# Graph layer on one core: edge sums by segments of eight tiles, with a 128-node one-hot as the stationary operand

## The chip, the cores and the metric

The kernel runs on one core of a Trainium2 chip. The metric is the device time of one execution in microseconds (us); lower is better. Times before are given as the median of three runs, and the profile is of one further execution.

The core has a matrix engine (PE; its weight loads are listed apart, as PEld), a vector engine (DVE), a scalar engine (ACT), a general engine (POOL, which here also issues the indirect gathers), and a queue engine (SP) that issues DMAs. Every engine runs its own instructions strictly in order and waits on semaphores.

## What is computed

There are 1250 nodes with 512 features and 21250 edges, sorted by destination. A first layer (normalise, relational products, sum over edges) makes a new `x`. The second layer, which the change touches, is this:

```python
h = relu(layernorm(x))
edge_feat = concat([h[src], h[dst], edge_attr])     # 512 + 512 + 64
m = mish(mish(edge_feat @ W1 + b1) @ W2 + b2)       # one message of 512 per edge
agg = segment_sum(m, dst, 1250)
u = mish(concat([h, agg]) @ W3 + b3)
x = x + layernorm(h + u @ W4 + b4) * gamma + beta
```

## The kernel before

Edges are cut into 168 tiles of 128 (`T`), and four tiles make one of 42 groups (`TG`, `GROUPS`). The kernel has four stages, one after the other, with all engines meeting between them: `layer0_stages`, `node_products` (what depends on a node alone, stored to memory for the gathers), `edge_mlp` (messages and their sums) and `node_mlp` (the two last products). Products of full precision are made of three products of rounded (fp32r) high and low parts.

`edge_mlp` is a software pipeline written out by hand: each engine has a function `step(i, d, j)`, and one step handles different phases of different groups. With d as the number of the step, the work of a step is this.

- **POOL** (`pool_program`): `rows_of_edges` waits until the product of `times(U1, X, ...)` of two groups earlier is done (semaphore `hid`), because that product reads the buffer `X[:, d % 2]`, and then issues four indirect gathers (line 1306), one for each tile, of the rows that belong to the source nodes. `left_sides` then makes fp32r parts of the edge attributes (lines 1335, 1336, 1338). A POOL step runs about three steps ahead of the other engines' step number.
- **DVE** (`dve_program`, in this order): `lo_part(d,1)`; `preactivation(d+2,0)`, which waits for all four gathers of its group; `preactivation(d+2,1)`; `window_rows(d+3)`, four small comparisons, SBUF to SBUF (line 1171); `preactivation(d+2,2)`; `times(U2,X2)` of group d-2, whose result is the message; `preactivation(d+2,3)`; `lo_part(d,2)`; `second_preactivation(d,0)`; `sum_up(d-2,0)`; `times(U1,X)` of group d+1; `lo_part(d,3)`; `second_preactivation(d,1)`; `sum_up(d-2,1)`; and so on. Both `times` are line 1187, 128x2048.
- **PE** (`pe_program`): per step 4 `edge_products` (2 matmuls each), 4 times `transposes`, 4 times `hidden_products` (12 matmuls of 512 columns each) and 4 times `sum_products`.
- **ACT** (`act_program`): sigmoid, arctan and sine of both hidden layers, and four `hi_part` copies (line 1122).
- **SP**: edge attributes, destination numbers and the windows of node rows.

The edge sum before, of one tile, takes the message as the stationary operand, 128 features by 128 edges, four times (line 1033), and a one-hot of the 16 nodes that the tile can reach as the moving operand. The 64 columns that come out are added to `aggt` at a start that DVE reads from `dst_row` into a register (`sum_up`, line 1212). DVE makes the one-hots of 16 columns (`one_hots`, line 1207). Where tiles are too wide for 16 nodes, a flag `wide` selects general loops; this input does not select them.

In `node_mlp` the residual `x1` lies in SBUF throughout, and POOL adds `beta` to it (`x1 + rows`, line 1610) tile by tile, between the parts that it makes for the products.

Of the kernel before, what the change touches and what calls it, by code (L numbers as in the profile page):

```python
# [45 lines left out]
BR = ED  # L46
ROWS = 8
# [26 lines left out]
def gnn_kernel(nc, x, src_t, dst_t, dst_e, etype, norm_t, edge_attr, bases, w_comp, h_bias, w1, b1,  # L74
# [8 lines left out]
    h0_v = h0_rows.rearrange(by_tile, p=NP)  # L83
    xa_v = xa_rows.rearrange(by_tile, p=NP)
    xb_v = xb_parts[0:N, :, :].rearrange("(t p) h f -> p t h f", p=NP)

    with ExitStack() as whole:
# [20 lines left out]
        x1 = sbuf(whole, "x1", [NP, NT, D])  # L108
# [23 lines left out]
        with ExitStack() as st:  # L132
            h1 = sbuf(st, "h1", [NP, NT, D])
            h1t = sbuf(st, "h1t", [P, KC, N])
            aggt = sbuf(st, "aggt", [P, KC, NPAD])
            with ExitStack() as edge_st:
# [7 lines left out]
                edge_weights = (w2_hi, w2_lo, wc_hi, wx, b2b)  # L144
                with ExitStack() as st2:
                    node_products(nc, st2, sbuf, psum, sem, x1, h1, h1t, aggt, edge_weights, ident,
                                  w1, b1, w2, b2, xa_v, xb_v, xb_parts)
                with ExitStack() as st2:
                    edge_mlp(nc, st2, sbuf, psum, sem, aggt, edge_weights, xa_rows, xb_parts,
                             edge_attr, src_idx, dst_idx, dst_e, dst_row, dst_rel, win_node, iota, ident, wide)  # L150
            with ExitStack() as st2:
                node_mlp(nc, st2, sbuf, psum, sem, x1, h1, h1t, aggt, ident, w3, b3, w4, b4, gamma,
                         beta, out_v)


def layer0_stages(nc, st, sbuf, psum, sem, G, first_parts, x1, src_idx, dst_idx, dst_row, dst_rel,
# [64 lines left out]
    norm_in = sem(st, "norm_in")  # L221
# [24 lines left out]
    w_s = sem(st, "w_s")  # L246
    w_mm = sem(st, "w_mm")
    w_add = sem(st, "w_add")
    w_node = sem(st, "w_node")
    pe_turns = sem(st, "l0_pe_turns")  # L250
    zero_at = sem(st, "zero_at")
# [57 lines left out]
    with nc.Block() as block:  # L309
# [27 lines left out]
        def _(eng):  # L337
# [25 lines left out]
            with eng.Else():  # L363
                gathers(eng, w_mm, WINDOWS)
# [7 lines left out]
        def _(eng):  # L372
# [5 lines left out]
            eng.dma_start(norm_sb, norm_t).then_inc(norm_in, 16)  # L378
# [3 lines left out]
            eng.wait_ge(zero_at, 1)  # L382
# [34 lines left out]
        def _(eng):  # L417
# [38 lines left out]
            with eng.Else():  # L456
                carry = carrier(eng, pe_turns)
                with eng.Fori(0, T // ROWS, 1) as i:
                    for q in range(ROWS):
                        eng.wait_ge(rows_in[q], 16 * i + 16)  # L460
                        carry()
                        with eng.Fori(0, WINDOWS, 1) as w:
                            n = (ROWS * i + q) * WINDOWS + w
                            eng.wait_ge(w_s, n + 1)
                            eng.wait_ge(w_add, n + 1)
                            products(eng, q, 0).then_inc(w_mm, 1)
                eng.wait_ge(w_mm, T * WINDOWS)
# [16 lines left out]
        def _(eng):  # L484
# [54 lines left out]
            eng.memset(zero[:, :], 0.0).then_inc(zero_at, 1)  # L539
# [19 lines left out]
            eng.wait_ge(wc_in, 16 * QT)  # L559
# [36 lines left out]
            eng.wait_ge(norm_in, 16)  # L596
# [39 lines left out]
            with eng.Else():  # L636
                eng.wait_ge(coef_at, 3 * COEFS)
                eng.wait_ge(g_zero, ZEROS)
                eng.sem_inc(w_add, 1)
                with eng.Fori(0, T // ROWS, 1) as i:  # L640
                    for q in range(ROWS):
                        t = ROWS * i + q
                        eng.wait_ge(w_add, t * WINDOWS + 1)
                        eng.tensor_copy(node[:, :], dst_idx[:, bass.ds(t, 1)]).then_inc(w_node, 1)
                        with eng.Fori(0, WINDOWS, 1) as w:
                            n = t * WINDOWS + w
                            eng.wait_ge(w_node, n + t + 1)
                            build_s(eng, t, q, node[:, :]).then_inc(w_s, 1)
                            eng.wait_ge(w_s, n + 1)
                            eng.tensor_scalar(node[:, :], node[:, :], -float(WN), None, ALU.add)\  # L650
                                .then_inc(w_node, 1)
                            eng.wait_ge(w_mm, n + 1)
                            add_to_g(eng, w * WN, 0).then_inc(w_add, 1)
                eng.wait_ge(w_add, T * WINDOWS + 1)
# [26 lines left out]
def node_products(nc, st, sbuf, psum, sem, x1, h1, h1t, aggt, edge_weights, ident, w1, b1, w2, b2,  # L681
                  xa_v, xb_v, xb_parts):
# [4 lines left out]
    w2_hi, w2_lo, wc_hi, wx, b2b = edge_weights  # L687
# [19 lines left out]
    ps = psum(st, "ab_ps", [P, 4, D])  # L707
    w1_in = [sem(st, f"w1_in{a}") for a in range(2)]
# [21 lines left out]
    with nc.Block() as block:  # L730
        @block.sync
        def _(eng):
# [10 lines left out]
            for half in range(2):  # L743
                eng.dma_start(rawc[half * ED:(half + 1) * ED, :], w1[2 * D:2 * D + ED, :])\
                    .then_inc(edge_in, 16)
            eng.wait_ge(pad_at, 2)
# [9 lines left out]
            eng.wait_ge(pad_out, 16)  # L756
# [4 lines left out]
        def _(eng):  # L761
# [52 lines left out]
            for t in range(NT):  # L814
# [5 lines left out]

                if t == 4:
# [8 lines left out]
        @block.gpsimd  # L830
        def _(eng):
            eng.memset(aggt[:, :, :].rearrange("p c n -> p (c n)"), 0.0)
# [35 lines left out]
        def _(eng):  # L868
# [9 lines left out]
            for t in range(NT):  # L878
# [5 lines left out]
                for a in range(2):  # L884
# [8 lines left out]
                    mm.then_inc(ab_mm, 1)  # L893


def edge_mlp(nc, st, sbuf, psum, sem, aggt, edge_weights, xa_rows, xb_parts, edge_attr, src_idx,
             dst_idx, dst_e, dst_row, dst_rel, win_node, iota, ident, wide):
# [12 lines left out]
    w2_hi, w2_lo, wc_hi, wx, b2b = edge_weights  # L910
    GF = TG * D
    X = sbuf(st, "X", [P, 2, GF])
    XB = sbuf(st, "XB", [P, 2, D])
    U1 = sbuf(st, "U1", [P, 2, GF])
    X2 = sbuf(st, "X2", [P, 2, GF])
    U2 = sbuf(st, "U2", [P, 2, GF])
# [6 lines left out]
    one = sbuf(st, "one", [P, 2, TG, WN])  # L923
# [34 lines left out]
    sum_at = sem(st, "sum_at")  # L958
    g_one = sem(st, "g_one")
    g_mm = sem(st, "g_mm")  # L960
    g_at = sem(st, "g_at")
# [763 lines left out]
```

## Time and profile before

| what | value |
|---|---|
| median of three runs (lowest, highest) | 1523.96 us (1523.03, 1525.76) |
| the profiled execution's own time | 1523.84 us |
| span of its records | 1522.1 us |
| stage `edge_mlp` within the span | about 575 to 1385 us |
| stage `node_mlp` within the span | about 1388 to 1522 us |
| DMA | 154.40 MB, mean 101 GB/s |

The span is what the records cover, from the first to the last; 1.7 us of the execution's own time lie around it. In a timeline each row gives the start of an instruction (or of some merged ones, with their number), its duration, its engine, line, operation and tiles, and in brackets how long the engine stood idle before it and what ended that. Matmuls and DVE instructions overlap the next one a little, so the distance from start to start is the price of one in a row of them, and the duration is slightly more.

### The profile page before, as it was taken

How to read it: one execution, taken by the hardware profiler on the slowest of the kernel's cores; microseconds unless marked ns; L12 is line 12 of the kernel's file. 1: busy time of each engine (PE TensorE's matmuls, PEld its weight loads, DVE VectorE, ACT ScalarE, POOL GpSimd, SP SyncE). 2: the span in 40 equal slices, each digit the busy share in tenths (PEclk: the TensorE clock that was granted, in tenths of full speed). 3: DMA queues.
4: the chain of work that ended last, by engine and by line, in shares of the span. 5: the costliest groups of instructions: out<-in, count | busy, mean ns of one | idle time of the engine just before them, and what ended most of it. 6: DMA issues, size and time to landing. Idle time of an engine off the chain costs nothing. (4 is left out here: it accounts for less than half of the span.)

```text
span 1522.1 us, 23572 instructions
## 1 busy us (share of the span) xinstructions
PE 1371.9 (90%) x7408; PEld 1148.3 (75%) x7408; DVE 1008.7 (66%) x1851; ACT 878.8 (58%) x777; POOL 496.3 (33%) x517
## 2 busy tenths in 40 slices
PE   4888888999998794899999999999999999995994
PEld 2777776777776572788888888888888888884773
DVE  7777776444444763677777777777777777752346
ACT  8100000333332323788888888888888888883551
POOL 2677775310000005333333333333333333202520
PEclk9999999999999795999999999999999999995997
DMA  5677775222221545333333333323333323203002
GB/s 147 184 206 206 205 219 171 63 79 73 77 77 49 166 127 152 95 88 94 86 88 89 96 93 97 86 86 89 86 93 87 88 86 92 55 1 111 0 1 67
DMA packets 65612, 154.40 MB, mean 101 GB/s; under 512 B 12874, under 2 KB 13426, under 8 KB 65562
## 3 DMA queue, kind: packets, MB, share of 16 engines
q0 software_dynamic: 26880, 88.10, 20.3%
q1 hardware_dynamic: 37586, 64.50, 14.8%
q10 hardware_dynamic: 1096, 1.20, 0.3%
q8 instruction: 23, 0.38, 0.1%
q14 instruction: 27, 0.22, 0.0%
HBM read 140.89 MB, written 12.87 MB: 101 GB/s over the span
## 5 line engine op out<-in xcount | busy, mean ns | idle before, releaser
L1306 POOL DMA_INDIRECT X<-xa_rows,src_idx x168 | 162.1, 965 | 543.0 <-DVE U L1187 424.2
L1026 PE MATMUL pz<-w_hi,h_hi 128*128 128x512 f32 x672 | 272.2, 405 | 0.0
L1026 PE MATMUL pz<-w_hi,h_lo 128*128 128x512 f32 x672 | 263.5, 392 | 0.0
L1026 PE MATMUL pz<-w_lo,h_hi 128*128 128x512 f32 x672 | 262.6, 391 | 0.0
L411 ACT ACTIVATE wb_hi<-coef 128x512 fp32r<-128x512 f32 x64 | 40.5, 633 | 355.2 <-PEq L468 210.2
L292 PE MATMUL l_ps<-S,rows 128*128 128x128 f32 x1344 | 186.3, 286 | 31.1 <-DMA rows<-h_rows,src_idx 15.9
L292 PEld LDWEIGHTS l_ps<-S,rows 128*128 128x128 f32 x1344 | 163.8, 194 | 53.5 <-issue 43.5
L1187 DVE TENSOR_TENSOR U<-U,X 128x2048 f32<-128x2048 f32 x84 | 191.8, 2284 | 6.9 <-ACT U L1115 6.2
L1033 PEld LDWEIGHTS pg<-one,U 128*128 128x128 f32 x1344 | 173.8, 198 | 17.1 <-DVE U L1187 6.5
L286 POOL DMA_INDIRECT rows<-h_rows,src_idx x168 | 163.1, 971 | 58.3 <-PE l_ps L292 32.5
L1033 PE MATMUL pg<-one,U 128*128 128x16 f32 x1344 | 164.8, 260 | 6.3 <-DVE U L1187 6.3
L1115 ACT ACTIVATE U<-U,quarter 128x2048 f32<-128x2048 f32 x84 | 168.4, 2005 | 0.5
L1192 DVE TENSOR_TENSOR h_lo<-pt,h_hi 128x512 fp32r<-128x512 f32 x168 | 115.8, 689 | 77.2 <-ACT h_hi L1122 56.5
L1200 DVE TENSOR_TENSOR X<-pz,b2b 128x512 f32<-128x512 f32 x168 | 115.0, 685 | 76.1 <-PE pz L1026 75.5
L1111 ACT ACTIVATE U<-U 128x2048 f32<-128x2048 f32 x84 | 159.7, 1902 | 0.1
L1122 ACT ACTIVATE h_hi<-pt 128x512 fp32r<-128x512 f32 x168 | 98.7, 587 | 98.8 <-PE pz L1026 52.2
L306 DVE TENSOR_TENSOR G<-G,l_ps 128x512 f32 x168 | 115.4, 687 | 58.4 <-PE l_ps L292 50.9
L1026 PEld LDWEIGHTS pz<-w_hi,h_lo 128*128 128x128 f32 x672 | 126.3, 188 | 29.3
L1026 PEld LDWEIGHTS pz<-w_lo,h_hi 128*128 128x128 f32 x672 | 126.9, 189 | 24.9
L1026 PEld LDWEIGHTS pz<-w_hi,h_hi 128*128 128x128 f32 x672 | 126.7, 189 | 24.9 <-DVE h_lo L1192 0.4
L479 PE MATMUL l_ps<-wb_hi,g_hi 128*125 128x512 f32 x320 | 128.4, 401 | 4.4 <-DVE g_lo L664 3.5
L661 DVE TENSOR_TENSOR wb_lo<-coef,wb_hi 128x512 fp32r<-128x512 f32 x64 | 45.6, 713 | 123.3 <-ACT wb_hi L411 123.3
(165 smaller groups left out, 2349.1 us busy)
## 6 DMA issues: line engine op xcount, KB each, us to landing
coef<-in_bases SPq DMA_DIRECT2D x64, 256.0 KB, 2.6
ea<-in_edge_attr SPq DMA_DIRECT2D x84, 128.0 KB, 2.7
wx<-xb_parts SPq DMA_DIRECT2D x168, 64.0 KB, 1.8
xb_parts<-parts_b SPq DMA_DIRECT2D x10, 448.0 KB
rows<-h_rows,src_idx POOLq DMA_INDIRECT x168, 3.7
dst_b<-in_dst_e SPq DMA_DIRECT2D x42, 64.0 KB, 2.4
X<-xa_rows,src_idx POOLq DMA_INDIRECT x168, 3.7
x<-in_x SPq DMA_DIRECT2D x5, 448.0 KB
```

Source lines behind the costliest of these rows:

```text
L286: eng.indirect_dma_start(rows[:, q, :], None, h0_rows, bass.IndirectOffsetOnAxis(ap=src_idx[:, t:t + 1], axis=0))\
L292: mm = eng.matmul(ps[:, bank, c * NB * WN:(c + 1) * NB * WN], rows[:, q, c * P:(c + 1) * P], S[:, q, :, :].rearrange("p b n -> p (b n)"), ...
L306: return eng.tensor_tensor(window, window, ps[:, bank, :].rearrange("p (m n) -> p m n", n=WN), ALU.add)
L479: mm = eng.matmul(b_ps[0:NP, k, :], a[:, s, cols], w[:, s, :], start=(m == 0 and n == 0), stop=(m == pieces - 1 and n == 2))
L1026: mm = eng.matmul(pz2[:, k % 2, :], part[:, k % 2, c * P:(c + 1) * P], w[:, c, :], start=(n == 0), stop=(n == 3 * KC - 1))
L1033: mm = eng.matmul(pg[:, k % 2, c * WN:(c + 1) * WN], U2[:, s, k * D + c * P:k * D + (c + 1) * P], one[:, s, k, :], start=True, stop=True)
L1111: eng.activation(u[:, d % 2, :], u[:, d % 2, :], ACT.Arctan).then_inc(done, 1)
L1115: eng.activation(u[:, d % 2, :], u[:, d % 2, :], ACT.Sin, bias=quarter[:, :], scale=-2.0)\
L1187: eng.tensor_tensor(u[:, d % 2, :], u[:, d % 2, :], z[:, d % 2, :], ALU.mult)\
L1192: eng.tensor_tensor(h_lo[:, k % 2, :], pt[:, k % 2, :], h_hi[:, k % 2, :].bitcast(F32), ALU.subtract).then_inc(lo_at, 1)
L1200: eng.tensor_tensor(X2[:, d % 2, k * D:(k + 1) * D], pz2[:, k % 2, :], b2b[:, :], ALU.add)\
L1306: eng.indirect_dma_start(X[:, s, k * D:(k + 1) * D], None, xa_rows, bass.IndirectOffsetOnAxis(ap=src_idx[:, t:t + 1], axis=0))\
```

## The change

- A one-hot now covers 128 nodes and is the stationary operand (`one`, fp32r). The messages move, 512 columns in a high part `u_hi` and a low part `u_lo`: two matmuls for a tile in place of four weight loads and four narrow products.
- DVE makes the one-hot of each tile (`one_hot`, 128x128) and the high part (`message_high`, a copy of 128x512 from SBUF to SBUF). Both stand where `sum_up` and `one_hots` stood; the first pair is just ahead of `times(U1,X)`.
- POOL makes the low part (`message_low`, a subtraction of 128x512, SBUF to SBUF), four for each group, behind `left_sides`.
- Eight tiles (a segment) accumulate in one PSUM bank. Every second step ACT copies it out (`segment_out`, first thing in its step), PE turns it back by four transposes (`segment_back`), and DVE adds 128x512 into `aggt` (`segment_add`). Segment j starts at node 60 j - 32, so no register is read.
- The sums run one step later (group d-3), the drain of the pipeline is two steps longer, and the loop begins a step later.
- For room, the buffer of `x1` holds `U2` during `edge_mlp`: `node_products` stores `x1` to memory (10 DMAs on SP), `node_mlp` loads it back (10 DMAs on SP, ahead of W4), and POOL's ten additions of `beta` move behind all its other work.
- `node_products` computes on DVE whether all segments fit (7 small operations behind tile 1, 3 behind tile 3, one transpose on PE) and joins the result to the flag.
- Semaphores of the general loops are merged; that path isn't taken.

On PE:

```diff
-        def sum_products(i, d, k):
...
-                window_products(d % 2, k).then_inc(sum_mm, 1)
+        def sum_products(i, d, k):
...
+            eng.wait_ge(one_at, t + 1)
+            eng.wait_ge(u_lo_at, t + 1)
+            if first:
+                wait(eng, seg_sb, segment(i, d))
+            eng.matmul(pg[:, 0, :], one[:, k, :], u_hi[:, k, :], start=first, stop=False)
+            eng.matmul(pg[:, 0, :], one[:, k, :], u_lo[:, k, :], start=False, stop=last)\
+                .then_inc(sum_mm, 1)
...
             if there(j, 0):
                 hidden_products(i, d, 1)
-            if there(j, -2):
-                sum_products(i, d - 2, 0)
-                sum_products(i, d - 2, 1)
+            if there(j, -4) and d % 2 == 1:
+                segment_back(i, d - 4)
+            if there(j, -3):
+                sum_products(i, d - 3, 0)
+                sum_products(i, d - 3, 1)
```

On ACT:

```diff
         def sigmoid_2(i, d):
...
-            wait(eng, sum_mm, tile(i, d - 1, 0))
+            wait(eng, u_lo_at, tile(i, d - 1, 0))
...
+        def segment_out(i, d):
+            eng.wait_ge(sum_mm, tile(i, d, TG))
+            wait(eng, seg_t, segment(i, d))
+            eng.activation(SG[:, :], pg[:, 0, :], ACT.Identity).then_inc(seg_sb, 1)
...
         def step(i, d, j):
+            if there(j, -4) and d % 2 == 1:
+                segment_out(i, d - 4)
             if there(j, -2):
                 arc(U2, i, d - 2, sig2, arc2)
```

On DVE:

```diff
+        def one_hot(i, d, k):
+            t = tile(i, d, k)
+            wait(eng, sum_mm, tile(i, d - 1, k) + 1)
+            eng.tensor_scalar(one[:, k, :], iota_e[:, :], seg_rel[:, bass.ds(t, 1)], None,
+                              ALU.is_equal).then_inc(one_at, 1)
+
+        def message_high(i, d, k):
+            wait(eng, sum_mm, tile(i, d - 1, k) + 1)
+            eng.wait_ge(msg, grp(i, d) + 1)
+            eng.tensor_copy(u_hi[:, k, :], U2[:, d % 2, k * D:(k + 1) * D]).then_inc(u_hi_at, 1)
...
                 second_preactivation(i, d, 0)
             if there(j, -2):
-                sum_up(i, d - 2, 0)
+                one_hot(i, d - 2, 0)
+                message_high(i, d - 2, 0)
             if there(j, 1):
                 times(U1, X, i, d + 1, sin1, hid)
...
+            if there(j, -4) and d % 2 == 1:
+                segment_add(i, d - 4)
```

On POOL:

```diff
+        def message_low(i, d, k):
+            t = tile(i, d, k)
+            eng.wait_ge(u_hi_at, t + 1)
+            eng.tensor_tensor(u_lo[:, k, :], U2[:, d % 2, k * D:(k + 1) * D],
+                              u_hi[:, k, :].bitcast(F32), ALU.subtract).then_inc(u_lo_at, 1)
+
         def step(i, d):
             rows_of_edges(i, d)
             left_sides(i, d + 1)
+            if d >= 5 and not general:
+                for k in range(TG):
+                    message_low(i, d - 5, k)
```

## Rows read from the trace of the kernel before

**Rows 1.** Page part 1, and busy times by window: PE, PEld, DVE, ACT, POOL, clock.

```profile
PE 1371.9 (90%) x7408; PEld 1148.3 (75%) x7408; DVE 1008.7 (66%) x1851; ACT 878.8 (58%) x777; POOL 496.3 (33%) x517
900.00:1000.00 100.00, 100.00 (x576) 86.07 (x575) 79.50 (x141) 88.70 (x67) 32.58 (x36) 1.00 0.31 87
520.00:530.00 10.00, 10.00 (x48) 8.04 (x47) 6.79 (x12) 5.49 (x8) 0.00 (x0) 1.00 0.40 121
```

**Rows 2.** Timeline of PE, one step of the edge stage.

```profile
900.46 0.48 PE L1026 MATMUL pz<-w_hi,h_hi 128*128 128x512 f32 x1
...
903.09 0.39 PE L1026 MATMUL pz<-w_hi,h_lo 128*128 128x512 f32 x1
903.32 1.85 PE L1033 MATMUL pg<-one,U 128*128 128x16 f32 x16
905.02 0.48 PE L1004 MATMUL pz<-wc_hi,ea_hl 128*128 128x512 f32 x1
...
917.37 0.60 PE L1016 MATMUL pt<-ident,U 128*128 128x128 f32 x4
...
918.64 0.48 PE L1026 MATMUL pz<-w_hi,h_hi 128*128 128x512 f32 x1
```

**Rows 3.** Timeline of DVE, one step, to the next step's first preactivation.

```profile
916.07 1.28 DVE L1183 TENSOR_TENSOR X<-X,pz 128x512 f32<-128x512 f32 x2
917.38 0.86 DVE L1171 TENSOR_SCALAR ea_n<-dst_b,win_node 32x128 fp32r<-32x128 int32 x4
...
918.88 2.29 DVE L1187 TENSOR_TENSOR U<-U,X 128x2048 f32<-128x2048 f32 x1
...
922.28 0.68 DVE L1200 TENSOR_TENSOR X<-pz,b2b 128x512 f32<-128x512 f32 x1
922.88 0.21 DVE L1212 TENSOR_TENSOR aggt<-aggt,pg 128x64 f32 x1
923.00 2.28 DVE L1187 TENSOR_TENSOR U<-U,X 128x2048 f32<-128x2048 f32 x1
...
933.86 1.27 DVE L1183 TENSOR_TENSOR X<-X,pz 128x512 f32<-128x512 f32 x2
```

**Rows 4.** Timeline of POOL, the same step: first and fourth gather, last attribute part.

```profile
926.04 0.98 POOL L1306 DMA_INDIRECT X<-xa_rows,src_idx  x1 [11.12 <-DVE U L1187]
...
929.85 0.96 POOL L1306 DMA_INDIRECT X<-xa_rows,src_idx  x1 [0.30 <-issue]
...
932.07 1.28 POOL L1338 TENSOR_TENSOR ea_hl<-ea,ea_n 64x512 fp32r<-64x512 f32 x1
```

**Rows 5.** Timeline of DVE near the stage's start, where preactivations waited for gathers.

```profile
615.98 2.29 DVE L1187 TENSOR_TENSOR U<-U,X 128x2048 f32<-128x2048 f32 x1 [1.21 <-ACT U L1115]
...
626.52 1.28 DVE L1183 TENSOR_TENSOR X<-X,pz 128x512 f32<-128x512 f32 x2 [2.17 <-DMA X<-xa_rows,src_idx]
```

**Rows 6.** Window comparisons against a POOL subtraction: timelines, and line 1171's durations (min/median/max).

```profile
596.47 1.28 POOL L1338 TENSOR_TENSOR ea_hl<-ea,ea_n 64x512 fp32r<-64x512 f32 x1
596.90 1.51 DVE L1171 TENSOR_SCALAR ea_n<-dst_b,win_node 32x128 fp32r<-32x128 int32 x4
L1171 DVE TENSOR_SCALAR ea_n<-dst_b,win_node x168: 266/272/925, 578.5 to 1300.7; 32x128 fp32r<-32x128 int32 x168
```

**Rows 7.** DVE subtractions alone and beside ten POOL additions in a row (layer 0).

```profile
290.48 0.81 DVE L664 TENSOR_TENSOR g_lo<-G,g_hi 128x625 fp32r<-128x625 f32 x1
294.57 1.90 DVE L664 TENSOR_TENSOR g_lo<-G,g_hi 128x625 fp32r<-128x625 f32 x1
L369 POOL TENSOR_TENSOR x<-x,bias x10: 1305/1751/1872, 292.8 to 308.2; 125x512 f32<-125x512 f32 x10
```

**Rows 8.** Groups by line and form: a cast within SBUF, an ACT copy from PSUM.

```profile
L810 DVE CAST pad_b<-rows_b 16x1024 fp32r<-16x1024 f32 x1 | 0.7, 681 | 0.0
L1122 ACT ACTIVATE h_hi<-pt 128x512 fp32r<-128x512 f32 x161 | 94.6, 587 | 95.7 <-PE pz L1026 50.5 <-PE pt L1016 45.2
```

**Rows 9.** Timeline of PE at the end of the edge stage: the last group's sums.

```profile
1378.10 7.01 PE L1033 MATMUL pg<-one,U 128*128 128x16 f32 x32 [3.27 <-DVE U L1187]
```

More of the change, by code:

```diff
@@ L46 @@
 BR = ED
+SEG = 2 * TG
+SEG_STEP = 60
+SEG_PAD = 32
+AGG = SEG_STEP * (T // SEG - 1) + P
+AGG_WINDOWS = -(-N // P)
 ROWS = 8
@@ L745, in _ @@
                     .then_inc(edge_in, 16)
+            for t in range(0, NT, 2):
+                for own in NP_CUTS:
+                    eng.dma_start(x1_v[own, t:t + 2, :], x1[own, t:t + 2, :]).then_inc(pad_out, 16)
             eng.wait_ge(pad_at, 2)
@@ L1029, in hidden_products, with turn_back, segment_back, window_sums @@
             mm.then_inc(z2_mm, 1)
-        def window_products(s, k):
-            for c in range(KC):
-                mm = eng.matmul(pg[:, k % 2, c * WN:(c + 1) * WN], U2[:, s, k * D + c * P:k * D + (c + 1) * P],
-                                one[:, s, k, :], start=True, stop=True)
-            return mm
-        def sum_products(i, d, k):
+        def sum_products(i, d, k):
+            t = tile(i, d, k)
+            first = grp(0, d) % 2 == 0 and k == 0
+            last = grp(0, d) % 2 == 1 and k == TG - 1
+            eng.wait_ge(one_at, t + 1)
[5 more added lines that the diff above has]
+                .then_inc(sum_mm, 1)
+        def turn_back(done):
+            for c in range(KC):
+                mm = eng.transpose(pg[:, 1, c * P:(c + 1) * P], SG[:, c * P:(c + 1) * P], ident[:, :])
+            mm.then_inc(done, 1)
+        def segment_back(i, d):
+            eng.wait_ge(seg_sb, segment(i, d) + 1)
+            wait(eng, seg_at, segment(i, d))
+            turn_back(seg_t)
+        def window_sums(i, d, k):
             if k == 0:
@@ L1092, in step @@
                 transposes(i, d + 1, 3)
-        steps(eng, plain_step if general else step, -3, GROUPS + 1)
+        steps(eng, plain_step if general else step, -3, GROUPS + 3)
     def act_program(eng, general):
@@ L1155, in step @@
                 hi_part(i, d + 1, 0)
-        steps(eng, plain_step if general else step, -2, GROUPS + 1)
+        steps(eng, plain_step if general else step, -2, GROUPS + 3)
     def dve_program(eng, general):
-        starts = [eng.alloc_register(f"l1_start{general}{k}") for k in range(TG)]
         eng.memset(quarter[:, :], HALF_PI).then_inc(quarter_at, 1)
@@ L1249, in plain_step @@
                 for k in range(TG):
-                    sum_up(i, d, k)
+                    window_adds(i, d, k)
         def step(i, d, j):
-            if there(j, -2):
-                eng.reg_load(starts, dst_row[0:1, bass.ds(tile(i, d - 2, 0), TG)])
             if there(j, 0):
@@ L1288, in step @@
             if there(j, -2):
-                sum_up(i, d - 2, 2)
-                sum_up(i, d - 2, 3)
-        eng.sem_inc(g_at if general else sum_at, 1 if general else 2)
-        steps(eng, plain_step if general else step, -4, GROUPS + 1)
+                one_hot(i, d - 2, 3)
+                message_high(i, d - 2, 3)
+            if there(j, -4) and d % 2 == 1:
+                segment_add(i, d - 4)
+        if general:
+            eng.sem_inc(seg_at, 1)
+        steps(eng, plain_step if general else step, -4, GROUPS + 3)
     def pool_program(eng, general):
-        carry = carrier(eng, pool_turns)
         xb_rows = xb_parts.rearrange("n h f -> n (h f)")
@@ L1350, in pool_program @@
         rows_of_edges(0, GROUPS - 1)
+        if not general:
+            for d in range(GROUPS - 6, GROUPS):
+                for k in range(TG):
+                    message_low(0, d, k)
     def branch(eng, program):
@@ L1443, in node_mlp @@
     in_lo_at = sem(st, "in_lo_at")
-    rows_in = [sem(st, f"rows5_in{n}") for n in range(4)]
+    rows_in = sem(st, "rows5_in")
     eps_at = sem(st, "eps2_at")
@@ L1488, in _ @@
                     .then_inc(w3_in[c], 16)
+            for t in range(0, NT, 2):
+                for own in NP_CUTS:
+                    eng.dma_start(x1[own, t:t + 2, :], x1_v[own, t:t + 2, :]).then_inc(x1_back, 16)
             eng.wait_ge(w_lo_at, 2)
```

245 lines of the change are left out of this document (146 added, 99 removed).

## The prediction

> **What bounds the kernel now.** I read the page's shares first, then the busy time by windows. Over the span PE is busy for 90%, and in the steady edge stage it never stops, at the upper level of its clock (2.4 GHz), while ACT rests 11% of the time, DVE 20% and POOL 67% [rows 1]. So PE sets the step of 18.18 us (900.46 to 918.64 [rows 2]), and cheaper sums on PE look like a gain. The second question is how near the next limit lies. For that I read the timelines of DVE and POOL in one step, and find a loop that does not pass through PE. The product `times(U1)` frees a buffer; POOL issues four gathers into it; the next step's first preactivation waits for all four; and from there DVE has to work down its list to the next `times(U1)`. Its parts: `times(U1)` starts at 923.00, the first gather at 926.04, the fourth at 929.85, and the preactivation at 933.86 [rows 3, 4]: 10.86 us at most. Where preactivations really waited for gathers, the same way took 10.54 us (615.98 to 626.52 [rows 5]). I take 10.7. The rest, preactivation to `times(U1)`, is 6.93 us (916.07 to 923.00 [rows 3]). Together that is 17.6 us: only 0.6 us below PE's step. Whatever PE saves beyond 0.6 us a step cannot be had, and all that is put on DVE between the two comes on top.
>
> **PE.** Removed per step: four tiles' sums, 1.70 us for two (903.32 to 905.02 [rows 2]), so 3.40. Added: eight matmuls of 512 columns at 0.23 (903.09 to 903.32), so 1.84, and four transposes every second step, 0.60 at most [rows 2], so 0.30. PE needs 1.26 us less, 16.9 a step. Over 42 groups this would be 53 us.
>
> **DVE, between preactivation and `times(U1)`.** Removed: one `sum_up`, 0.12 us (922.88 to 923.00 [rows 3]). Added ahead of `times(U1)`: one one-hot and one high part. The one-hot is nearest to the window comparisons, four in 0.86 us, so 0.2 [rows 3]. For the copy of 512 elements within SBUF the nearest row is a cast of 1024 within SBUF in 0.68 us [rows 8], so 0.33; the upper bound is an ordinary 512-element instruction, 0.60 from start to start (922.28 to 922.88 [rows 3]). So +0.41, up to 0.68: 7.34 us, and the loop becomes 18.04. The other three pairs, and `segment_add`, lie behind `times(U1)`, in the 10.7 us for which DVE waits for the gathers anyway; if that cover were gone they would cost about 2 us a step.
>
> **POOL's low parts, and what they collide with.** Four subtractions of 128x512 follow `left_sides`. One such addition alone takes 1.3 us [rows 7], 5.2 a step; POOL is busy for a third of the time [rows 1], so by its own load they are hidden. But look when they run. `left_sides` ends 10.35 us after `times(U1)` (923.00 to 932.07 + 1.28 [rows 3, 4]). The next preactivation starts at 10.7. So the low parts run from just before it until 5 us behind it. In these 5 us DVE has the two preactivations (one operand from PSUM), and then the four `window_rows`, which read and write SBUF. Once before, a POOL subtraction met them: the four took 1.51 us in place of 0.86, and the first of them 0.925 in place of 0.272; it sat until the subtraction was about over [rows 3, 6]. With ten POOL additions in a row, a DVE subtraction within SBUF took 1.90 us in place of 0.81, and the additions' median was 1.75 in place of 1.31 [rows 7]: they take turns, one instruction each. So I expect the first comparison to wait for the second low part (ready at 1.3 us, free at 2.25), and the three others to come one by one behind the next two low parts. Low parts: -0.25, 1.0, then 2.45 and 3.9 with a comparison of 0.2 between, until 5.15; the last comparison ends at about 5.6, instead of 2.2. That is +3.4 us on the loop: 7.34 + 3.4 + 10.7 = 21.44 us a step. Bounds: nothing, if comparisons and low parts pass each other; +1.5, if the first waits 0.95, the other three follow it at once, and `times(U2)` then waits 0.6 for the third low part; +3.4. I take the last, because ten POOL instructions in a row are the nearest case.
>
> The Trainium skill, "SBUF — State Buffer", section "Who interferes with whom", states this as a rule: the pair of ports that DVE and GpSimd share is an exclusive lock, held for a whole instruction, and a DVE instruction with two SBUF inputs, or a copy, cast or `tensor_scalar` in a two-port mode, contends for it. By that rule the trace agrees, and the end "nothing" would fall away.
>
> **ACT, and the wait that is added there.** `segment_out` stands first in ACT's step and waits for the last sum of the step before; arctan, and the high part that the next low part and preactivation wait for, are queued behind it. The copy itself is at most 0.59 us every second step [rows 8], and ACT rests 2.0 us a step (11.3% of 18.18 [rows 1]). The wait is covered as long as DVE waits for gathers; at a step of 21 us PE is done with the sums early enough, and I cost it at nothing. `sigmoid_2` now waits for the low parts, which end 5 us behind the preactivation, well before it.
>
> **The ends.** Low parts run in POOL's steps 5 to 40, so 36 steps carry the loop's price: 36 x (21.44 - 18.18) = 117 us. At the stage's end the last group's sums, 7.01 us [rows 9], become four low parts of 1.3, two matmuls, copy, transposes and addition: even, within 5 us. In `node_products` the small DVE operations and the stores of `x1` lie beside PE, which is full there [rows 1]; 1 us. In `node_mlp` the load of `x1` stands ahead of W4's on SP, and ten POOL additions of 1.3 [rows 7] move behind all else, beside DVE's last work: between 0 and 13 us; I take 3, since only the few DVE instructions of that stretch that touch them can wait. Together +4. Merged semaphores, the register load that falls away and the loop's later start change instructions that nothing waits for here.
>
> Sum: 1523.84 (the profiled execution, span 1522.1 plus 1.7 around it, 0.1 below the median) + 117 + 4 = 1645 us.
>
> **Rivals.**
> - Partly blocked: comparisons wait once, not four times. +1.5 a step is 54 us, 1582 us. For it speaks that short DVE instructions follow each other in 0.2 us [rows 3]; against it the ten additions [rows 7]. Chance 0.24.
> - Nothing collides: the loop through the gathers alone, 18.04, a step like before: -5 + 4, 1523 us, and with the bounds of copy and gather 1513 to 1538. The single stretched comparison [rows 6] speaks against it. Chance 0.20.
> - Faster: PE stays the bound. It decides where the loop through the gathers is under 16.9 us, for which gathers would have to land 1.1 us earlier. Then -53 + 4, 1475 us. For it: PE never rests [rows 1]. Against it: the waits on gathers [rows 5]. Chance 0.10.
> - Dearer: the high parts also hold up POOL while it issues gathers, two copies of 0.33 us within the 3.8 us of four issues [rows 4, 8]: +0.66 a step, 24 us more, 1669 us. Nothing in the trace shows it. Chance 0.08. The same page of the Trainium skill, section "SBUF: two separate sides", says so: while DVE runs a copy in a two-port mode, GpSimd cannot write descriptors. No row of the kernel before has such a copy beside a gather.
>
> **How the numbers follow.** The forecast has 0.38, between 1619 (each of three low parts lets go 0.2 us early in 36 steps, 22 us, and ends that cost nothing) and 1670 (the dearer copy, 0.27 x 36 = 10, and 15 more at the ends). The dearer rival with the same bounds reaches 1694. A measurement of this kernel tells 0.2%, 3 us, from no change. Slower by more: 0.38 + 0.24 + 0.08 and 0.08 of the third case, 0.78. Within: 0.06. Faster: 0.10 + 0.06, 0.16. The range goes from 1514 to 1690; it leaves out the faster rival, a little of the third case and the last of what lies above.
>
> **What would show it.** In the profile after: line by line, the comparisons of `window_rows` at a mean near 1 us, not 0.27; POOL's low parts right against them in the timeline; DVE's first preactivation released by the gathers' DMA in most steps; PE idle for some 4 us a step, waiting for `lo_part` and `times(U1)`. If the comparisons stay at 0.27 us, the step is near 18 us and the forecast is wrong; if PE has no idle time, the loop through the gathers was misread.

## The result, and the profile after

The changed kernel takes 1646.38 us, the median of four runs (1643.43 to 1647.38); the kernel before, run beside it, takes 1523.49 us (four runs, 1521.86 to 1525.76). The ratio is 1.0802, its 95% interval 1.0782 to 1.0822: slower by 8%, and 1.4 us above the 1645 us that were predicted. The profiled execution after took 1647.38 us, with a span of 1645.6; the span grew by 123.5 us.

The busy times after, from the page, and from one window of the steady edge stage (PE, PEld, DVE, ACT, POOL, PE's granted clock), stand against [rows 1]:

```profile
PE 1374.4 (84%) x6485; PEld 1088.5 (66%) x6485; DVE 1185.8 (72%) x1882; ACT 889.6 (54%) x798; POOL 721.0 (44%) x687
800.00:1000.00 200.00, 174.49 (x780) 137.17 (x781) 174.83 (x253) 150.30 (x118) 109.11 (x105) 0.95 0.27 78
```

PE was busy all the time in the steady stage; now it rests for 25.5 of 200 us, and no engine is full. That is the picture of a loop through several engines, each waiting in turn. Here is one turn of it: DVE's timeline from one `times(U1)` to the next (some rows left out). `U2` now lies in the buffer of `x1`, and the rows call it `x`.

```profile
970.15 2.28 DVE L1271 TENSOR_TENSOR U<-U,X 128x2048 f32<-128x2048 f32 x1
...
978.16 0.62 DVE L1290 TENSOR_SCALAR one<-iota_e,seg_rel 128x128 fp32r<-128x128 f32 x1
978.70 0.83 DVE L1296 CAST u_hi<-x 128x512 fp32r<-128x512 f32 x1
...
980.79 1.29 DVE L1267 TENSOR_TENSOR X<-X,pz 128x512 f32<-128x512 f32 x2
982.11 3.84 DVE L1255 TENSOR_SCALAR ea_n<-dst_b,win_node 32x128 fp32r<-32x128 int32 x4
...
986.59 2.28 DVE L1271 TENSOR_TENSOR x<-x,X 128x2048 f32<-128x2048 f32 x1
...
990.58 0.28 DVE L1290 TENSOR_SCALAR one<-iota_e,seg_rel 128x128 fp32r<-128x128 f32 x1
990.78 0.42 DVE L1296 CAST u_hi<-x 128x512 fp32r<-128x512 f32 x1
991.11 2.28 DVE L1271 TENSOR_TENSOR U<-U,X 128x2048 f32<-128x2048 f32 x1
```

And POOL's timeline of the same turn: first and fourth gather, the three attribute parts, the four low parts.

```profile
973.18 1.10 POOL L1396 DMA_INDIRECT X<-xa_rows,src_idx  x1 [8.68 <-DVE U L1271]
...
977.11 0.96 POOL L1396 DMA_INDIRECT X<-xa_rows,src_idx  x1 [0.30 <-issue]
978.07 0.62 POOL L1424 CAST ea_hl<-ea 128x512 fp32r<-128x512 f32 x1
978.63 0.61 POOL L1425 CAST ea_n<-ea 64x512 fp32r<-64x512 f32 x1
979.32 1.36 POOL L1427 TENSOR_TENSOR ea_hl<-ea,ea_n 64x512 fp32r<-64x512 f32 x1
980.65 5.02 POOL L1433 TENSOR_TENSOR u_lo<-x,u_hi 128x512 fp32r<-128x512 f32 x4
```

The four comparisons of `window_rows` (line 1255) took 3.84 us, where they took 0.86 in [rows 3]. A timeline merges neighbours into one row; asked for in short windows it shows the single instructions, DVE's first, POOL's behind them:

```profile
982.11 1.14 DVE L1255 TENSOR_SCALAR ea_n<-dst_b,win_node 32x128 fp32r<-32x128 int32 x1
983.18 1.32 DVE L1255 TENSOR_SCALAR ea_n<-dst_b,win_node 32x128 fp32r<-32x128 int32 x1
984.42 1.33 DVE L1255 TENSOR_SCALAR ea_n<-dst_b,win_node 32x128 fp32r<-32x128 int32 x1
985.68 0.27 DVE L1255 TENSOR_SCALAR ea_n<-dst_b,win_node 32x128 fp32r<-32x128 int32 x1
...
981.88 1.29 POOL L1433 TENSOR_TENSOR u_lo<-x,u_hi 128x512 fp32r<-128x512 f32 x1
983.12 1.29 POOL L1433 TENSOR_TENSOR u_lo<-x,u_hi 128x512 fp32r<-128x512 f32 x1
984.37 1.30 POOL L1433 TENSOR_TENSOR u_lo<-x,u_hi 128x512 fp32r<-128x512 f32 x1
```

One comparison ends as each low part ends (983.25 against 983.17, 984.50 against 984.41, 985.75 against 985.67), and the fourth runs alone, in 0.27 us, when POOL is done. I measured this in all 36 steps that have low parts: the last comparison ends 0.28 to 0.67 us after the last low part, in every one of them, although the first one begins anywhere from 1.31 to 4.77 us behind the start of the low parts. So the low parts' end sets when DVE goes on, whenever the comparisons began. The line's durations (min/median/max) over those steps, against 266/272/925 in [rows 6]:

```profile
L1255 DVE TENSOR_SCALAR ea_n<-dst_b,win_node x144: 270/520/1380, 664.0 to 1410.3; 32x128 fp32r<-32x128 int32 x144
```

The 123.5 us by stage, each worked out from the same event in both traces: 1.4 up to the first comparison of the edge stage (578.53 to 579.88), and 0.2 from there to the first of the next events. 109.6 in the 36 steps from the preactivation at 662.64 to the last at 1428.49 (before 661.07 to 1317.33), 3.04 a step. 4.4 from there to the first load of `node_mlp` (71.15 to 75.54). 8.0 in `node_mlp` (133.58 to 141.57).

`node_mlp` is the stage whose growth I had under-priced. SP's queue there, and ACT's first use of W4:

```profile
1504.03 2.64 SPq L1592 DMA_DIRECT2D raw<-in_w  x4
1506.71 7.71 SPq L1596 DMA_DIRECT2D x<-x_rows  x10
1514.93 0.40 SPq L1598 DMA_DIRECT2D raw<-in_w  x1
...
1530.46 1.92 ACT L1677 ACTIVATE w_hi<-raw 128x2048 fp32r<-128x2048 f32 x1 [8.09 <-DMA raw<-in_w]
```

Before, the same two instructions, with no reload of `x1` ahead of them:

```profile
1398.36 0.37 SPq L1490 DMA_DIRECT2D raw<-in_w  x1
...
1407.07 1.90 ACT L1569 ACTIVATE w_hi<-raw 128x2048 fp32r<-128x2048 f32 x1
```

From the stage's first load (1388.48 before, 1504.03 after) ACT's cast of W4 starts 18.6 us in before and 26.4 us in after, 8.09 of it a wait for the load.

### The profile page after: what moved, and what is told of

The parts are those of the page before. It is cut to its first block and busy times, and to the rows that moved or that the text cites. A ratio compares the mean times of both kernels' runs of the same rounds, so it can differ in the third digit from the quotient of the medians.

```text
span 1645.6 us, 21740 instructions
## 1 busy us (share of the span) xinstructions
PE 1374.4 (84%) x6485; PEld 1088.5 (66%) x6485; DVE 1185.8 (72%) x1882; ACT 889.6 (54%) x798; POOL 721.0 (44%) x687
## 3 DMA queue, kind: packets, MB, share of 16 engines
q0 software_dynamic: 26880, 88.10, 18.7%
## 5 line engine op out<-in xcount | busy, mean ns | idle before, releaser
L1087 PE MATMUL pz<-w_hi,h_hi 128*128 128x512 f32 x672 | 284.1, 423 | 61.2 <-DVE X L1284 61.1
L1087 PE MATMUL pz<-w_hi,h_lo 128*128 128x512 f32 x672 | 275.5, 410 | 0.0
L1087 PE MATMUL pz<-w_lo,h_hi 128*128 128x512 f32 x672 | 274.3, 408 | 0.0
L1433 POOL TENSOR_TENSOR u_lo<-x,u_hi 128x512 fp32r<-128x512 f32 x168 | 218.9, 1328 | 38.4 <-DVE u_hi L1296 38.4
L1087 PEld LDWEIGHTS pz<-w_hi,h_hi 128*128 128x128 f32 x672 | 132.5, 197 | 104.3 <-DVE X L1284 40.0
L1087 PEld LDWEIGHTS pz<-w_lo,h_hi 128*128 128x128 f32 x672 | 133.1, 198 | 28.7
L1065 PE MATMUL pz<-wc_hi,ea_hl 128*128 128x512 f32 x168 | 82.8, 493 | 76.5 <-DVE X L1267 61.1
L1267 DVE TENSOR_TENSOR X<-X,pz 128x512 f32<-128x512 f32 x168 | 110.8, 682 | 25.1 <-DMA X<-xa_rows,src_idx 23.0
L486 PE MATMUL l_ps<-wb_hi,g_lo 128*125 128x512 f32 x320 | 127.3, 398 | 0.0
L486 PE MATMUL l_ps<-wb_lo,g_hi 128*125 128x512 f32 x320 | 127.0, 397 | 0.0
```

The source lines that it names most:

```text
L486: mm = eng.matmul(b_ps[0:NP, k, :], a[:, s, cols], w[:, s, :], start=(m == 0 and n == 0), stop=(m == pieces - 1 and n == 2))
L1065: eng.matmul(pz1[:, k % 2, :], ea_hl[:, s, k * P:(k + 1) * P], wc_hi[:, :], start=True, stop=False)
L1087: mm = eng.matmul(pz2[:, k % 2, :], part[:, k % 2, c * P:(c + 1) * P], w[:, c, :], start=(n == 0), stop=(n == 3 * KC - 1))
L1267: eng.tensor_tensor(own, own, pz1[:, k % 2, :], ALU.add).then_inc(z1_at, 1)
L1433: eng.tensor_tensor(u_lo[:, k, :], U2[:, d % 2, k * D:(k + 1) * D], u_hi[:, k, :].bitcast(F32), ALU.subtract).then_inc(u_lo_at, 1)
```

## The experiments

The theory (T1) is the prediction's: low parts on POOL and DVE instructions that stay within SBUF take turns, and the comparisons of `window_rows` stand on the loop where they meet. The main rival (T2) is that POOL's list, ACT's new wait, or both, set the step. All experiments edit the changed kernel. The kernel before took 1522.61, 1523.91, 1522.32 and 1523.87 us beside the four sets of runs. All but the last experiment are single runs, and the four runs of the changed kernel spread over 4 us, so a difference below that shows nothing by itself.

**Without the low parts.** POOL makes none, and PE multiplies the high part twice; the sums lose their low part. Where PE and `sigmoid_2` waited for low parts, they wait for high parts.

```diff
-                for k in range(TG):
-                    message_low(i, d - 5, k)
...
-            eng.matmul(pg[:, 0, :], one[:, k, :], u_lo[:, k, :], start=False, stop=last)\
+            eng.matmul(pg[:, 0, :], one[:, k, :], u_hi[:, k, :], start=False, stop=last)\
```

> The low parts are left out: POOL makes none, and PE multiplies the high part twice, so the matmuls and all else stay and the sums are of twice the high parts. Theory 1 (port): the low parts hold SBUF against DVE's small instructions, and then the loop through the gathers sets the step. Without them the four window comparisons are back at 0.87 us, the step is 18.0 to 18.3 in place of 21.28, and the time 1525 to 1545 us. Theory 2 (list): the step is set by ACT's wait ahead of segment_out and by DVE's longer list, whoever else uses the port: over 1600 us.

Measured: 1535.89 us. The line of the comparisons is back to what it was before:

```profile
L1255 DVE TENSOR_SCALAR ea_n<-dst_b,win_node x144: 271/272/281, 659.3 to 1304.7; 32x128 fp32r<-32x128 int32 x144
```

The step is 18.44 us (mean of 35 steps). It alternates: about 18.0 us in one step and 18.7 in the next. A short step is the loop that the prediction worked out, `times(U1)` to the first preactivation to the next `times(U1)`:

```profile
922.49 2.28 DVE L1271 TENSOR_TENSOR U<-U,X 128x2048 f32<-128x2048 f32 x1
...
933.12 1.28 DVE L1267 TENSOR_TENSOR X<-X,pz 128x512 f32<-128x512 f32 x2
...
940.47 2.28 DVE L1271 TENSOR_TENSOR U<-U,X 128x2048 f32<-128x2048 f32 x1
```

That is 10.63 us through the gathers and 7.35 on DVE, where the prediction had 10.7 and 7.34. In the long steps DVE waits for a high part that ACT has queued behind `segment_out`. So 110 of the 123 us hang on the low parts; of the 13 us that remain above the kernel before, `node_mlp` has 9.5 in this trace (143.05 against 133.58).

**ACT's copy of the segment later.** `segment_out` behind arctan and the second high part, in place of first.

```diff
         def step(i, d, j):
-            if there(j, -4) and d % 2 == 1:
-                segment_out(i, d - 4)
             if there(j, -2):
                 arc(U2, i, d - 2, sig2, arc2)
             if there(j, 0):
                 hi_part(i, d, 1)
+            if there(j, -4) and d % 2 == 1:
+                segment_out(i, d - 4)
```

> segment_out moves behind arctan and the high part of tile 1 in ACT's step, so that these no longer queue behind its wait for the sums (3.6 us in every second step). Theory 1 (port): the gathers and the comparisons stay, and only what the wait adds beyond the gathers, up to 0.7 us in 18 steps, goes: 1630 to 1646 us. Theory 2 (list): most of 18 x 3.6 us comes back, about 1585 us.

Measured: 1643.78 us, 2.6 below the changed kernel and within the spread of its own runs. In the waits of after between 700 and 1300 us (waiting engine, tile and line, releaser: us, times, longest) ACT's new wait is large:

```profile
ACT SG L1190 <- PE pg L1101: 53.6, 15, 3.6
...
DVE h_lo L1276 <- ACT h_hi L1205: 24.4, 23, 1.7
...
DVE X L1267 <- DMA X<-xa_rows,src_idx: 3.8, 5, 2.7
```

3.6 us in every second step would be some 64 us over 36 steps, and taking it away gave 2.6, with a step of 21.25 in place of 21.27: the comparisons began earlier, and still ended with the last low part. Their durations show it.

```profile
L1255 DVE TENSOR_SCALAR ea_n<-dst_b,win_node x144: 270/1070/1342, 663.8 to 1409.5; 32x128 fp32r<-32x128 int32 x144
```

The median doubled, from 520 to 1070 ns, at the same step. What DVE gained in time it spent in front of the low parts.

**The comparisons elsewhere.** `window_rows(d+4)` behind `times(U1)`, in place of `window_rows(d+3)` between the preactivations; POOL issues gathers then.

```diff
-            if there(j, 3):
-                window_rows(i, d + 3)
...
                 times(U1, X, i, d + 1, sin1, hid)
+            if there(j, 4):
+                window_rows(i, d + 4)
```

> window_rows is taken from between the preactivations and put a step earlier, right behind times(U1), when POOL waits or issues gathers. Theory 1 (port): the comparisons go back to 0.87 us for four, but times(U2) then meets a low part and waits 0.7 us on average; the way from preactivation to times(U1) shortens by 1.9 to 2.8 us, so 1560 to 1605 us. Theory 2 (list): the list is as long as before, 1640 us or more.

Measured: 1566.24 us, a step of 19.06. The low parts are all still there, and 80 us have gone; the length of POOL's list alone does not set the step of the changed kernel. What they meet now is `times(U2)`, two operands in SBUF; its durations there, against 2281/2283/2287 for the products of 128x2048 in the kernel before:

```profile
L1271 DVE TENSOR_TENSOR x<-x,X x32: 2286/3059/3279, 701.3 to 1290.8; 128x2048 f32<-128x2048 f32 x32
L1271 DVE TENSOR_TENSOR U<-U,X x32: 2275/2278/2281, 706.6 to 1296.2; 128x2048 f32<-128x2048 f32 x32
```

`times(U1)`, which runs when POOL stands still, is untouched.

**Both moves.** The segment's copy later and the comparisons behind `times(U1)`.

> Both moves, segment_out and window_rows. Theory 1 (port): once the comparisons are out of the way, ACT's wait is the next to be late in every second step (18.3 against 18.0 for the gathers before contention), so the second move is worth more than alone: 1545 to 1580 us. Theory 2 (list): as for segment_out alone, about 1585 us.

Measured: 1530.16 us, below the whole range expected. Moving ACT's copy, worth 2.6 us alone, is worth 36 on top of the comparisons' move. With the comparisons moved alone, steps of 18.0 and of 19.95 us alternate; with both moves they are 18.0 nearly throughout (18.16 in the mean). So ACT's wait had come onto the loop in every second step. DVE's timeline of one step, and POOL's low parts in it:

```profile
903.44 2.28 DVE L1271 TENSOR_TENSOR U<-U,X 128x2048 f32<-128x2048 f32 x1
...
913.74 1.28 DVE L1267 TENSOR_TENSOR X<-X,pz 128x512 f32<-128x512 f32 x2 [0.26 <-DMA X<-xa_rows,src_idx]
...
920.42 0.74 DVE L1290 TENSOR_SCALAR one<-iota_e,seg_rel 128x128 fp32r<-128x128 f32 x1
...
921.42 2.28 DVE L1271 TENSOR_TENSOR U<-U,X 128x2048 f32<-128x2048 f32 x1
...
914.00 7.08 POOL L1433 TENSOR_TENSOR u_lo<-x,u_hi 128x512 fp32r<-128x512 f32 x4
```

The collision has moved and not gone. The low parts end at 921.08, the one-hot that stands ahead of `times(U1)` ends with them, at 921.16, and `times(U1)` starts 0.34 us behind their end; in 32 of 34 steps between 670 and 1300 us it is 0.34 or 0.35. The 17.98 us of this step, 10.30 to the preactivation and 7.68 from there, lie near the 18.04 of the predicted loop by chance: the 7.68 hold no comparisons, but some 1.2 us in which `times(U2)` and the one-hot are held.

**The first pair behind `times(U1)`.** Alone, and then with the two other moves.

```diff
-            if there(j, -2):
-                one_hot(i, d - 2, 0)
-                message_high(i, d - 2, 0)
             if there(j, 1):
                 times(U1, X, i, d + 1, sin1, hid)
+            if there(j, -2):
+                one_hot(i, d - 2, 0)
+                message_high(i, d - 2, 0)
```

> The first pair of one-hot and high part is moved from just ahead of times(U1) to just behind it, alone. Theory: everything on DVE between preactivation and times(U1) is on the loop; the pair costs 0.6 us there undisturbed and up to 1.5 when a low part holds it: 0.6 to 1.5 us in 36 steps, 1592 to 1625 us. Rival: only the comparisons and ACT's wait in segment_out set the step, and the low parts run against whatever stands there instead: 1640 to 1648 us.

Measured: 1632.32 us, between the two ranges. 14 us in 36 steps is 0.39 a step, less than the 0.53 of the pair. It left the loop, but the last comparison now ends 0.48 us behind the last low part in the mean, where it was 0.41; the rest of the difference was not traced.

> All three moves in the edge stage: segment_out behind arctan and the second high part, window_rows of the group after next but two behind times(U1), the first one-hot and high part behind times(U1) too. With the first two moves the step was 18.0 us, again a loop of 10.3 us through the gathers and 7.7 us on DVE, 1.2 us of these in the pair. Theory: without the pair the loop is 16.8 us, PE's own work of some 17.3 sets the step, 0.65 us less in 36 steps: 1500 to 1512 us. Rival: the pair then delays lo_part 3 and with it PE's hidden products, or the low parts stretch something else: 1525 to 1540 us.

Measured: 1580.45 us, 50 slower than without this move, and outside both ranges; the rival was right in kind and too cheap. DVE's fourth pair, and POOL beside it:

```profile
911.66 1.45 DVE L1290 TENSOR_SCALAR one<-iota_e,seg_rel 128x128 fp32r<-128x128 f32 x1
913.03 1.55 DVE L1296 CAST u_hi<-x 128x512 fp32r<-128x512 f32 x1
...
911.68 1.29 POOL L1427 TENSOR_TENSOR ea_hl<-ea,ea_n 64x512 fp32r<-64x512 f32 x1
912.92 5.24 POOL L1433 TENSOR_TENSOR u_lo<-x,u_hi 128x512 fp32r<-128x512 f32 x4
```

Half a microsecond later on DVE was enough: the one-hot now runs into POOL's subtraction and the high part into the first low part, 2.84 us in place of the 0.53 of a free pair, ahead of the preactivation. The step went from 18.16 to 19.52.

**W4 ahead of the reload of `x1`.** Alone, and with the three moves.

```diff
+            eng.wait_ge(w_lo_at, 2)
+            eng.dma_start(raw[:, 0:KC, :], w4.rearrange("(c p) n -> p c n", p=P)).then_inc(w4_in, 16)
             for t in range(0, NT, 2):
                 for own in NP_CUTS:
                     eng.dma_start(x1[own, t:t + 2, :], x1_v[own, t:t + 2, :]).then_inc(x1_back, 16)
-            eng.wait_ge(w_lo_at, 2)
-            eng.dma_start(raw[:, 0:KC, :], w4.rearrange("(c p) n -> p c n", p=P)).then_inc(w4_in, 16)
```

> In node_mlp the load of W4 is issued ahead of the ten reloads of x1, nothing else. Theory: node_mlp grew by 8 us because ACT waited 8.1 us longer for W4; all of it comes back: 1636 to 1641 us. Rival: the growth is POOL's ten beta additions at the end beside DVE's normalisation, and W4's delay has cover: 1644 to 1648 us.

Measured: 1637.70 us, 8.7 below the changed kernel and inside the theory's range. The stage itself gave less back: `node_mlp` takes 135.05 us in this trace, 6.5 below the 141.57 of the changed kernel and 1.5 above the 133.58 before, with ACT's cast 18.85 us in (1500.86 to 1519.71). The rest of the 8.7 lies outside the stage, within the spread of the runs. So most of the growth of `node_mlp` was this order of two loads; what the other 1.5 us are, the ten additions or something else, was not tried.

> The three moves of the edge stage and W4 ahead of the x1 reload together. If the parts add up: 8 us below the three moves alone, 1492 to 1504 us, 20 to 30 below the kernel before. If the end of node_mlp is set by something that the earlier W4 does not move: as with the three moves alone.

Measured: 1574.35 us, 6.1 below the three moves alone; `node_mlp` itself is 7.9 shorter (142.64 to 134.77). The two parts add up within 3 us; the absolute figure was missed because it stood on the expectation for the three moves.

**The fourth pair out of the low parts' way.** It goes ahead of `second_preactivation(d,3)`; for that, PE's sum of the fourth tile goes right behind that of the third. Once with all four moves from above, once with the first pair left where the change has it.

```diff
             if there(j, -3):
                 sum_products(i, d - 3, 2)
+                sum_products(i, d - 3, 3)
...
-            if there(j, -3):
-                sum_products(i, d - 3, 3)
...
-            if there(j, 0):
-                second_preactivation(i, d, 3)
             if there(j, -2):
                 one_hot(i, d - 2, 3)
                 message_high(i, d - 2, 3)
+            if there(j, 0):
+                second_preactivation(i, d, 3)
```

> As with all four moves together (1574 us), and the fourth one-hot and high part stands ahead of second_preactivation 3 in place of behind it; so that it can, PE's sum of the fourth tile stands right behind that of the third. With the three moves of the edge stage alone the fourth pair ran beside the low parts: 1.45 and 1.55 us in place of 0.2 and 0.34, 2.5 us a step. Theory: what a low part holds depends only on which DVE instruction stands opposite; the pair moves into DVE's 1.1 us of rest ahead of the low parts, and the step falls from 19.4 to 17.2 to 17.5 us: 1574 less 36 times 1.9 to 2.2, 1495 to 1508 us. Rival: the low parts then hold times(U2) or the first one-hot as long, and the step stays above 18.5: 1540 to 1575 us.

Measured: 1511.37 us, 63 below the same kernel without this move, 3 above the upper end expected: most steps are 17.4 or 17.7 us and their mean is 17.77, where 17.2 to 17.5 was expected.

> The same, but with the first one-hot and high part left ahead of times(U1), where the change has them. Theory: the loop holds them again, 0.6 to 1.2 us a step more than without: the two moves of segment_out and window_rows gave a step of 18.0 us, of which the fourth pair's 0.5 us goes away: 17.5 us, with W4 first 1500 to 1512 us, and slower than the kernel with the first pair moved by 5 to 25 us. Rival: the first pair behind times(U1) delays lo_part 3 and PE more than it gives: this one is the faster of the two.

Measured: 1517.54 us. The order of the two is as expected, 6.2 us apart; they lie 3 and 6 us above the upper ends.

**A fifth low part.** A dose of the suspected cost: POOL makes one more, of 448 columns, ahead of the fourth, into a buffer that nothing reads.

```diff
             eng.wait_ge(u_hi_at, t + 1)
+            if k == TG - 1:
+                eng.tensor_tensor(u_more[:, :], U2[:, d % 2, k * D:(k + 1) * D - 64],
+                                  u_hi[:, k, 0:D - 64].bitcast(F32), ALU.subtract)
             eng.tensor_tensor(u_lo[:, k, :], U2[:, d % 2, k * D:(k + 1) * D],
```

> POOL does a fifth low part in every step, ahead of the fourth, of 448 columns into a buffer that nothing reads; nothing else is changed. Theory: the last comparison of window_rows ends with the last low part, so the whole instruction lands in the step: 448/512 of 1.25 us is 1.1 us, in 36 steps 39 us, 1680 to 1692 us. Rival 1: four comparisons have taken their turns after four low parts, and a fifth passes unnoticed beside products with an operand in PSUM: 1643 to 1655 us. Rival 2: the long steps are set by ACT's wait in segment_out, every second step, and POOL has time left over: below 1655 us too.

Measured: 1689.47 us, 43.1 more; the step over the last 35 is 22.28 us against 21.19, so 1.09 more. POOL's extra instruction, and DVE's comparisons of the same step:

```profile
908.21 1.13 POOL L1435 TENSOR_TENSOR u_more<-x,u_hi 128x448 fp32r<-128x448 f32 x1
909.31 1.26 POOL L1437 TENSOR_TENSOR u_lo<-x,u_hi 128x512 fp32r<-128x512 f32 x1
...
908.30 2.75 DVE L1256 TENSOR_SCALAR ea_n<-dst_b,win_node 32x128 fp32r<-32x128 int32 x4
```

The comparisons end at 911.05, 0.48 after the last low part (910.57). The whole instruction lands in the step, as T1 said; both rivals fall.

**The best version, timed.** All moves from above together: the kernel that took 1511.37 us.

> The kernel that came out best, timed in rounds: segment_out later, window_rows and the first pair behind times(U1), the fourth pair ahead of second_preactivation 3, W4 ahead of x1. One run gave 1511.4 beside 1522.3 for the kernel before: 1508 to 1514 us, ratio 0.991 to 0.995. If the one run was a lucky one: 0.997 to 1.003.

Measured: 1509.69 us, median of five runs (1506.76 to 1513.27), beside 1523.87 for the kernel before: ratio 0.9906, interval 0.989 to 0.9921. It is 0.9% below the kernel before, and the interval leaves out 1. Its busy times in the steady stage, in the order PE, PEld, DVE, ACT, POOL, clock:

```profile
800.00:1000.00 200.00, 197.53 (x935) 156.84 (x936) 190.97 (x305) 182.54 (x143) 156.41 (x128) 1.00 0.33 96
```

Its timelines, of POOL and then of DVE:

```profile
911.38 7.16 POOL L1432 TENSOR_TENSOR u_lo<-x,u_hi 128x512 fp32r<-128x512 f32 x4
...
913.82 2.32 DVE L1270 TENSOR_TENSOR x<-x,X 128x2048 f32<-128x2048 f32 x1 [0.28 <-ACT x L1197]
...
917.99 2.70 DVE L1270 TENSOR_TENSOR U<-U,X 128x2048 f32<-128x2048 f32 x1
```

PE rests for 1.2%, at a granted clock of 1.00. The collision is not gone: the low parts face `times(U2)` and the start of `times(U1)` and take 7.16 us for four in place of 5.02, and the two products are held in turn: 2.49 and 2.71 us in the median between 700 and 1300 us, in place of 2.28. There DVE's preactivations still waited 19 times for the gathers, 15.4 us in all, so the loop through the gathers still lies close to PE's step.

## Why the prediction was right, and where it was not

The predicted time, 1645, and the measured one, 1646.38, agree by more than the steps deserve: the term of the 36 steps was 7 us too large, that of the ends 10 us too small, and the two errors nearly cancel. By the steps of the prediction:

- **The loop.** That cheaper sums on PE would bring little, because the loop through gathers and DVE lies only just below PE's step: right. In the short steps without the low parts the loop is 17.98 us, of 10.63 and 7.35; predicted were 18.04, of 10.7 and 7.34.
- **Low parts and comparisons take turns.** Right, in place, manner and size. From `times(U1)` to the first low part: 10.45 predicted (10.7 less 0.25; its own rows, in which `left_sides` ends at 10.35, would make it 0.35), 10.54 measured, mean of 36 steps. From there to the last comparison's end: 5.85 predicted (0.25 + 5.6), 5.51 measured (5.10 of low parts, 0.41 behind them). From there to the next `times(U1)`: 5.14 predicted (7.34 less 2.2), 5.17 measured. Together 21.44 predicted, 21.21 measured. The same turns before took 18.22, so these 36 cost 107.6 us more, and 109.6 counted from preactivation to preactivation, not 117. The rivals that nothing or only one comparison collides fall with the short windows. The Trainium skill, "SBUF — State Buffer", section "Who interferes with whom", says that the shared ports of DVE and GpSimd (POOL here) are held as an exclusive lock. By that sentence the trace agrees: a comparison of 0.27 us takes up to 1.38 beside a low part. The preactivations, with one operand in PSUM, run beside low parts too and show none of it: their median is 680 ns and their maximum 690.
- **The pair ahead of `times(U1)`.** 0.2 and 0.33 us expected, 0.20 and 0.33 from start to start where nothing runs against it (990.58, 990.78, 991.11 above).
- **Who releases the preactivation.** Wrong. I expected the gathers' DMA in most steps; between 700 and 1300 us it was the DMA in 5 of 28, 3.8 us in all. Elsewhere DVE came later than the gathers, after ACT's high part or its own stretched one-hot and high part. It did not count, because the comparisons end with the low parts however late they begin. For the same reason their duration is no measure of the loss: their mean over these steps was 774 ns and their median 520, below the mean "near 1 us" I named.
- **ACT's copy of the segment, costed at nothing.** Right in the sum (2.6 us, within the spread), wrong in its reason. I wrote that PE is done with the sums early enough at this step; ACT waited up to 3.6 us for them. The cover was the comparisons' end, which the low parts set. Without the low parts every second step is 0.7 us longer; with the comparisons moved it is 1.95, and taking the wait away there gave 36 us, the difference of the third and fourth experiment. An edit at nothing needs the name of its cover, and I named the wrong one.
- **The high parts and the gathers.** The dearer rival, copies on DVE that hold up the issue of gathers, is there but small. Over the kernel a gather took 957 ns in the median (952 to 1210) after, and 960 (953 to 990) before. Only the first of a group, next to the one-hot and the high part behind `times(U1)`, is longer: 1.10 us in the rows above, 0.98 in [rows 4]. It ends at 974.28, and the high part beside it ran from 973.74 to 974.16. The fourth gather then starts 6.96 us behind `times(U1)`, in place of 6.85: 0.11 us a step, not 0.66. The Trainium skill, "SBUF — State Buffer", section "SBUF: two separate sides", says that GpSimd cannot write descriptors while DVE runs such a copy in a two-port mode. By that sentence the trace agrees for this gather, and 0.11 us is what it costs here.
- **PE's own step.** I had 16.9 us. The best version, with PE busy for 98.8%, has steps of about 17.55 us, so PE needs some 17.3 (without the low parts, 94.5% of 18.44 gives 17.4): of the 1.26 us I had taken off, 0.75 to 0.85 came. Where the rest lies was not tried.
- **The ends.** `node_products` 1.4 (predicted 1), the end of the edge stage 4.4 (even, within 5): inside what was said. `node_mlp` 8.0 against 3, and here a step failed: I saw that the reload of `x1` stands ahead of W4 on SP, then priced only the additions of `beta`. The load behind it was not followed to ACT's cast, which came 7.8 us later, and that was most of the growth: with W4 first the stage gave 6.5 of the 8.0 back.

The resting time of PE, 12.8% of a step or 2.7 us, was smaller than the 4 I named. PE's work took longer, some 18.5 us of a step, where the best version needs 17.3; its granted clock was 0.95 in the mean of this stretch (1.00 in some 20 us, 0.83 in others) and 1.00 there.

## What to carry to other kernels

When work is split over two engines that share a way to memory, put the timelines of both side by side and ask which instruction of the one stands opposite which of the other; a tiny instruction on the critical loop can be held until all the long ones of its neighbour are done. Look for the event that is pinned (here the comparison's end to the low part's end, in all steps) rather than at mean durations or at the longest wait, since what is saved ahead of a pinned event is lost in front of it. And when a DMA is put into a queue, follow the one behind it to its first user.

## What the runs showed of the hardware that was not expected

- Here order decided more than amount. Moving 0.53 us of DVE work from ahead of `times(U1)` to behind it made the kernel 50 us slower in one order of the rest (1530.16 to 1580.45) and, with the fourth pair moved as well, 6.2 us faster (1517.54 to 1511.37; all six runs of the latter kernel, 1506.76 to 1513.27, lie below).
- Both sides wait. With the comparisons moved, a product of 128x2048 took up to 3.28 us in place of 2.28 beside the low parts; in the best version four low parts took 7.16 us in place of 5.02 beside such products.
- POOL's casts take part too: in the rows after, a one-hot and a high part beside them took 0.62 and 0.83 us (978.16 and 978.70), where free ones take 0.28 and 0.42. So can the end of a gather: in the best version a one-hot that started 0.39 us into the fourth gather took 0.64 us (908.10 to 908.74) and ended 0.07 behind it.
